# A local transformer beside a recurrent network: stage calls in a new order, PSUM copies split anew, recurrent hops by a table

## The chip, the cores and the metric

The kernel runs on the 8 cores of one Trainium2 chip, all with the same program. Two cores share a sequence: both compute the layers spoken of here in full, for 512 tokens, and the last layers split their queries. The time is that of the slowest core for one launch, in microseconds. Engines: TensorE (PE: matmul and transpose), VectorE (DVE), ScalarE (ACT), GpSimd (POOL), and SyncE (SP), which only issues transfers. They run each its own list of instructions in a fixed order, and wait for each other by semaphores.

## The reference, cut to what matters

The reference is a chain of four blocks of a network on float32 tokens with 128 features. Only block 1 is touched. Its two halves both start from the normalised stream, a recurrent network of two layers (`_L1_attn_ref`) and a local transformer of six (`_L1_ffn_ref`); the results are joined by a product of SiLU of the one with the other. A layer of the local transformer is

```
q, k, v = split(shift_tokens(x) @ Wqkv[i])             # 16 heads of 64
q = l2norm(q) * q_scale[i];  k = l2norm(k) * k_scale[i]
q = q*cos*scale + rotate_half(q)*sin*scale             # k with 1/scale
sim  = q . k * 8, masked; window of 32 with the 32 keys before it
x = (softmax(sim) @ v) @ Wo[i] + x
x = (a * gelu(gate)) @ W2[i] + b2[i] + x               # a, gate = split(LN(shift_tokens(x)) @ W1[i] + b1[i])
```

and the recurrent network, in each of its layers, has a time mix (a gated linear recurrence over tokens, computed here by levels of doubling size), and a channel mix (squared ReLU), each with a layer norm and a shift by one token.

## The kernel before, in words

`local_layers` issues both halves in one phase. The 512 tokens are four tiles of 128. A **unit** is one tile with half of its heads (8 of 16): 8 units in each of 6 layers, 48 in all. Each engine has one Python loop over **steps** `i`; in step `i` it issues stage `j` of unit `unit_at(i - j)`, so that up to six units are in flight, one stage apart. A layer begins every `PERIOD` = 11 steps, of which 8 take a new unit and 3 take none, since the first unit of a layer needs the finished first tile of the layer before. The feed-forward part works on whole tiles, `forward_at(i, j)`, from step 6 behind a tile's second unit.

A unit goes like this. `project`: q and k, two matmuls into PSUM banks 0 and 1. `square` (ScalarE), `sum_squares` (VectorE), `root_of_sum` (ScalarE: Relu, Ln, Exp, Square), `measure` and `refine` (VectorE), `normalise` twice (VectorE). `rope` on GpSimd multiplies each side by two tables (four instructions of 128x512), and `rope` on VectorE adds. TensorE turns queries and keys (`turn_queries`, `turn_keys`); they are copied out of PSUM. `values`: one matmul, a copy, and two or three SyncE transfers that lay the values out by window. `score`: 32 small matmuls. `mask_scores` and `find_maxima` (VectorE), `exponential` (ScalarE, 8 instructions, each with a sum), `total` (VectorE: the reciprocal of the sums), `finish_probs` (GpSimd, two multiplications), `turn_probs` in two parts with copies (TensorE and a copying engine), `weigh` (32 matmuls), `copy_context`. Behind a tile's two units come `project_out`, `residual`, and the feed-forward: `centre`, `square_centred`, `variance`, `fold_variances`, a root with the next unit's, `spread`, `scale`, `bias`, `up_gate`, `take_gate`, `gelu`, `up`, `gated`, `down`, `finish`.

PSUM is shared: bank 2 holds in turn the turned keys, the values and the context; bank 6 the turned queries and both parts of the turned probabilities; bank 3 all of the feed-forward; the recurrent network has bank 7.

What sets the order of work is the text of each engine's loop. Between stage calls stand four marks, `beside.reach(reached[i][q])` with q from 0 to 3. There an engine issues its part of the recurrent network up to a **hop** (a numbered stage, 89 for a layer, 186 in all; hops depend each on the one before, mostly across engines). The numbers come from `hops_reached`: at most one hop a mark, in all four marks of a step where at most 3 units were begun in the last 6 steps, in three of them with 4 or 5 units, in the last one with 6.

`Tables.need` (L583) issues a load of ScalarE's table where the function set that is wanted differs from the one held: Exp and Ln need one, GELU and Tanh another.

Lines in the profile that matter here: L768 `project`, L775 and L785 turned queries and keys, L795 values, L814 scores, L825 turned probabilities, L840 `weigh`, L852 `project_out`, L943 squares, L963, L970 and L976 ScalarE's copies (queries, values, first probabilities), L985 exponentials, L1004 GELU, L1044 `total`, L1063, L1068 and L1074 VectorE's copies (context, keys, second probabilities), L1097 `normalise`, L1105 VectorE's rope addition, L1114 mask, L1119 maxima, L1218 `finish_probs`, L1231 GpSimd's rope, L585 table loads, and lines from 1330 the recurrent network (L1509: one of its matmuls; L1596 and L1598: ScalarE's copies there).

Of the kernel before, what the change touches and what calls it, by code (L numbers as in the profile page):

```python
# [14 lines left out]
P = 128  # L15
# [486 lines left out]
REACH = 32  # L502
# [85 lines left out]

class Beside:
# [13 lines left out]
def hops_reached(steps, has_gelu, busy):  # L603

    reached, hop, waited = [], 0, 0
    for i in range(steps):
        row = []
        for q in range(4):
            wanted = i >= 1 and q >= (0 if busy(i) <= 3 else 1 if busy(i) <= 5 else 3)
            if wanted and hop in TANH_HOPS and not (q == 3 and has_gelu(i)) and waited < PATIENCE:  # L610
                waited += 1
                wanted = False
            if wanted:
                hop, waited = hop + 1, 0
            row.append(min(hop, ALL_HOPS))
        reached.append(row)
    return reached


def local_layers(nc, m, ins, w, scale_tables, for_attention, for_forward, tables, stream, middle, h, s_out):  # L620
# [35 lines left out]
    STEPS = PERIOD * F1_LAYERS + 8  # L656
# [11 lines left out]
    def forward_at(i, j):  # L668

        u = unit_at(i - j - 6)  # L670
        return u // 2 if u is not None and u % 2 else None

# [12 lines left out]
    for i in range(STEPS):  # L685
        root_before.append(steps_so_far)
        if unit_at(i) is not None or forward_at(i, 1) is not None:
# [4 lines left out]
    reached = hops_reached(STEPS, lambda i: forward_at(i, 2) is not None, lambda i: begun(i) - begun(i - 6))  # L692

    def columns(i):
        return slice(0 if unit_at(i) is not None else 16, 17 if forward_at(i, 1) is not None else 16)
# [5 lines left out]
    with phase(nc, "attention_loaded0 attention_loaded1 forward_loaded0 forward_loaded1 "  # L701
                   "qk_product qT_product kT_product v_product score_product pT_product pv_product out_product "
                   "squared logged rooted kT_copied qT_copied v_copied exp_done pT_copied context_copied "
                   "root_step unit_normed k_roped q_roped masked_step inverted resid_done rope_done probs_ready "
# [6 lines left out]
            root_step, unit_normed, k_roped, q_roped, masked_step, inverted, resid_done, rope_done, probs_ready,  # L711
# [16 lines left out]
        def _(sp):  # L728
            beside = Beside(recurrent[4](sp))
            fetch(sp, m, "recurrent0", recurrent_loads(m, ins))  # L730
            for u in range(U):
# [18 lines left out]
                beside.reach(reached[PERIOD * layer + n + 4][0])  # L750
# [4 lines left out]
        def _(pe):  # L755
            def project(u):
                t, half = place(u)
                layer = layer_of(u)
                if u % UNITS == 0:
                    attention_ready(pe, layer)  # L760
                if layer >= 1 and half == 0:

                    pe.wait_ge(down_added, UNITS // 2 * (layer - 1) + t + 1)
                tokens = stream[:, t * P:t * P + P]
                for i, name in enumerate(("q", "k")):
                    if u >= 1:
# [2568 lines left out]
```

## Time and profile before

| what | us |
|---|---|
| median of 3 runs (lowest to highest) | 1314.29 (1309.16 to 1319.47) |
| profiled execution, span of its slowest core (core 4) | 1303.4 |
| spans of all cores | 1292.4 to 1303.4 |
| in it, the phase of `local_layers` | 695, from 70 to 765 |
| in it, what follows | 538 |

The profile is of one execution. For that execution there is no other time than the span from its first to its last instruction, so differences are worked out on the span and compared with the median of the runs, 10.9 us above it. The busy shares of the page are means over the whole span; the phase of `local_layers` lies in slices 3 to 24 of the 40. Step borders are read from instructions that occur once in a step: `total` for VectorE, `normalise` for the begin of a unit. The first `normalise` of the six layers is at 78, 183, 310.5, 420.7, 536.4 and 655 us.

### The profile page before, as it was taken

How to read it: one execution, taken by the hardware profiler on the slowest of the kernel's cores; microseconds unless marked ns; L12 is line 12 of the kernel's file. 1: busy time of each engine (PE TensorE's matmuls, PEld its weight loads, DVE VectorE, ACT ScalarE, POOL GpSimd, SP SyncE). 2: the span in 40 equal slices, each digit the busy share in tenths (PEclk: the TensorE clock that was granted, in tenths of full speed). 3: DMA queues.
4: the chain of work that ended last, by engine and by line, in shares of the span. 5: the costliest groups of instructions: out<-in, count | busy, mean ns of one | idle time of the engine just before them, and what ended most of it. 6: DMA issues, size and time to landing. Idle time of an engine off the chain costs nothing. (4 is left out here: it accounts for less than half of the span.)

```text
span 1303.4 us, 22182 instructions; the slowest of 8 cores (1292.4 to 1303.4 us)
## 1 busy us (share of the span) xinstructions
PE 986.5 (76%) x7374; PEld 635.5 (49%) x7374; DVE 912.6 (70%) x2260; ACT 726.7 (56%) x1955; POOL 636.1 (49%) x507
## 2 busy tenths in 40 slices
PE   5457877888888788778888976777877665788765
PEld 2134555576556556556765664233434332646443
DVE  4568868877885897698689734799999996132112
ACT  1237764775867687467668843555555454244222
POOL 0446735664661674367357400488878887000000
PEclk9668997999998999699999976566566766687777
DMA  5012110311221031003201106000000000000000
GB/s 151 0 43 87 53 44 10 116 42 34 77 60 47 27 104 56 13 12 113 59 1 46 38 13 208 1 1 1 1 1 1 1 1 1 1 1 1 1 1 4
DMA packets 15807, 47.88 MB, mean 37 GB/s; under 512 B 2768, under 2 KB 3280, under 8 KB 14672
## 3 DMA queue, kind: packets, MB, share of 16 engines
q1 hardware_dynamic: 15696, 46.48, 11.4%
q8 instruction: 60, 0.98, 0.3%
q14 instruction: 51, 0.42, 0.1%
HBM read 28.25 MB, written 0.13 MB: 22 GB/s over the span
## 5 line engine op out<-in xcount | busy, mean ns | idle before, releaser
L1218 POOL TENSOR_TENSOR slabs<-slabs 128x384 f32<-128x384 f32 x96 | 93.9, 1000 | 180.9 <-DVE slabs L1044 180.8
L2167 POOL TENSOR_SCALAR slabs<-slabs 128x512 f32<-128x512 f32 x64 | 126.1, 1971 | 70.6 <-DVE slabs L2136 70.6
L985 ACT ACTIVATE slabs<-slabs 128x96 f32<-128x96 f32 x384 | 138.1, 361 | 16.2 <-DVE slabs L1119 16.0
L93 POOL TENSOR_TENSOR slabs<-slabs,constants 128x4 f32<-128x4 f32 (+3 forms) x22 | 19.9, 904 | 255.5 <-DVE slabs L2810 110.1
L1231 POOL TENSOR_TENSOR slabs<-slabs 128x512 f32<-128x512 f32 x96 | 123.0, 1310 | 18.1 <-DVE slabs L1097 11.8
L1978 PE MATMUL psum<-constants,slabs 128*128 128x128 f32 x288 | 68.5, 386 | 83.3 <-POOL slabs L2170 80.5
L1231 POOL TENSOR_TENSOR slabs<-slabs,weights 128x512 f32<-128x512 f32 x96 | 123.1, 1311 | 12.9 <-DVE slabs L1105 12.9
L1978 PEld LDWEIGHTS psum<-constants,slabs 128*128 128x128 f32 x288 | 45.2, 193 | 116.3 <-POOL slabs L2170 107.2
L2136 DVE MAX8 slabs<-annex 128x8 f32<-128x272 f32 x256 | 99.4, 430 | 0.0
L943 ACT ACTIVATE slabs<-psum 128x512 f32<-128x512 f32 x96 | 55.9, 593 | 57.6 <-PE psum L768 57.3
L1105 DVE TENSOR_TENSOR slabs<-slabs 128x512 f32<-128x512 f32 x96 | 83.2, 867 | 1.9 <-POOL slabs L1231 1.9
L2170 POOL TENSOR_TENSOR slabs<-slabs 128x512 f32<-128x512 f32 x64 | 81.3, 1271 | 5.3
L2141 DVE MATCH_REPLACE8 annex<-slabs,annex 128x272 f32<-128x272 f32 x192 | 80.5, 427 | 0.0
L585 ACT ACT_TABLE_LOAD x62 | 79.5, 1283 | 1.1
L1078 DVE TENSOR_REDUCE slabs<-slabs 128x8 f32<-128x512 f32 x96 | 62.0, 676 | 20.1 <-ACT slabs L943 20.0
L2061 ACT ACTIVATE slabs<-psum 128x512 f32<-128x512 f32 x72 | 42.0, 589 | 59.2 <-PE psum L1978 59.1
L985 ACT ACTIVATION_READ_ACCUMULATOR slabs<-slabs 128x1 f32 x384 | 71.7, 187 | 0.0
L825 PE MATMUL psum<-constants,slabs 128*96 128x128 f32 x384 | 62.9, 289 | 11.3 <-ACT slabs L976 3.9
L840 PE MATMUL psum<-slabs 96*64 96x64 f32 x1536 | 60.0, 236 | 6.5 <-issue 5.5
L1969 PE MATMUL psum<-slabs 8*128 8x512 f32 x128 | 62.2, 923 | 3.4 <-ACT slabs L2069 3.4
L768 PE MATMUL psum<-slabs 128*128 128x512 f32 x96 | 54.5, 696 | 12.1 <-DVE slabs L1097 6.6
L1097 DVE TENSOR_TENSOR slabs<-psum,slabs 128x512 f32<-128x512 f32 x96 | 61.7, 684 | 1.1
(459 smaller groups left out, 2510.3 us busy)
## 6 DMA issues: line engine op xcount, KB each, us to landing
slabs<-slabs SPq DMA_DIRECT2D x48, 192.0 KB, 2.5
slabs<-F1A SPq DMA_DIRECT2D x3, 2176.0 KB, 10.4
annex<-F1A SPq DMA_DIRECT2D x3, 2176.0 KB, 9.9
slabs<-slabs SPq DMA_DIRECT2D x48, 128.0 KB, 2.5
slabs<-S SPq DMA_DIRECT2D x4, 645.0 KB, 11.2
slabs<-slabs SPq DMA_DIRECT2D x36, 64.0 KB, 2.1
weights<-M SPq DMA_DIRECT2D x1, 2048.0 KB, 13.8
slabs<-F1F SPq DMA_DIRECT2D x3, 580.5 KB, 4.2
```

What stands on the lines that cost most here:

```text
L585: self.nc.scalar.preload_act_table_set(name)
L825: last = nc.tensor.transpose(ps[0:KEYS, 6, n * P:n * P + P], probs[u % 2][part][:, n, :], m.ident)
L985: last = nc.scalar.activation(probs[u % 2][n // 4][:, n % 4, :], masked[:, n, :], ACT.Exp, bias=shifts[:, n:n + 1], accum_out=denom[:, n:n ...
L1105: nc.vector.tensor_tensor(roped[:, at, :].rearrange("p h (s i) -> p h s i", s=2), cosines[:, at, :].rearrange("p h (s i) -> p h s i", s=2) ...
L1218: nc.gpsimd.tensor_tensor(own, own, scale, ALU.mult).then_inc(probs_ready, 1)
L1231: nc.gpsimd.tensor_tensor(out[:, at, :], normed[u % 2][:, side, :, :], table, ALU.mult).then_inc(rope_done, 1)
L1969: nc.tensor.matmul(score_bank(n), q[rows, h // 4, b * SEQ + t * P:b * SEQ + t * P + P], keys[rows, h // 4, cols(b)], start=True, stop=True ...
L1978: last = nc.tensor.transpose(turn_bank(n)[:, k * P:k * P + P], probs_of(g, j)[:, k * P:k * P + P], m.ident)
L2136: nc.vector.max(out, among).then_inc(picked[b], 1)
L2141: nc.vector.match_replace(out=among, in_to_replace=eight, in_values=among, imm_value=MASKED).then_inc(picked[b], 1)
L2167: nc.gpsimd.tensor_scalar(kept[n % 2], scores[slot], tops[:, slot, TOPK - 1:TOPK], None, ALU.is_ge).then_inc(kept_ready, 1)
L2170: nc.gpsimd.tensor_tensor(probs[j], probs[j], kept[n % 2], ALU.mult).then_inc(probs_ready, 1)
```

## The change

No arithmetic is changed. These things are:

- On all four engines the stage calls stand in a new order in the step. Scores go from the end of step j=2 to the head of step j=3, values from j=3 to the head of j=4. ScalarE issues the exponentials ahead of GELU instead of last, VectorE issues `total` of the same unit near the end of that step (before: at the head of the next), and the rope addition of the keys at the end of step j=1 instead of j=2 behind the mask. GpSimd does the queries' rope ahead of `finish_probs`.
- Copies out of PSUM: keys and context go to ScalarE, values and the first probabilities to VectorE.
- Hops come from a table, `HOPS_AT`, with 0 to 3 of them (of 184) at each mark of each step; `finish` issues the last two.
- TensorE's waits go through `Once`, which leaves out a wait already made; several look further back (`score` waits for the mask of the units begun by step i-4, `turn_probs`, `weigh`, `turn_queries` and `turn_keys` in like manner). Every feed-forward matmul names all users of bank 3.
- The semaphore of GpSimd's rope is split into one for queries and one for keys. The loop has 72 steps instead of 74; the last two were empty.

The core of the diff:

```diff
+HOPS_AT = (
+    "0100 3012 2100 0001 0300 0102 0321 0120 1001 1001 0000 0001 0103 0012 0010 0110 "
+    "0110 1001 0011 0001 1021 1200 0000 1102 2001 1110 2020 0020 2131 1001 0200 2011 "
+    "0110 0101 1202 0012 3211 1011 0011 1000 0000 1010 1002 0100 1100 1012 1011 1100 "
+    "0000 2110 2001 1000 1010 0101 1010 0110 1012 1010 0010 0020 0101 1011 0001 0001 "
+    "1102 0110 0210 0120 1100 2100 0020 1031 ")
...
 # TensorE
             for i in range(STEPS):
-                beside.reach(reached[i][0])
+                values(i - 4); spread(8); score(i - 3); centre(7)
                 project(i)
-                variance(1)
                 turn_queries(i - 2)
                 weigh(i - 5)
-                turn_probs(i - 4, 0)
+                reach 0; variance(7); up(9)
                 reach 1
-                up(3); up_gate(2); turn_keys(i - 2); project_out(0); down(3)
+                up_gate(8); turn_probs(i - 4, 0); turn_keys(i - 2); project_out(6)
                 reach 2
-                turn_probs(i - 4, 1); values(i - 3); score(i - 2)
+                down(9)
                 reach 3
-                spread(1); centre(0)
+                turn_probs(i - 4, 1)
 # ScalarE
-                reach 0; square_centred(1); copy_values(i - 4); bias(2); square 0, 1; copy_queries(i - 2)
+                square_centred(7); square 0; bias(8); reach 0; square 1; copy_queries(i - 2)
                 reach 1
-                root_of_sum; copy_probs(i - 4, 0)
+                copy_context(i - 5); root_of_sum
                 reach 2
-                gelu(2)
+                copy_keys(i - 2); exponential(i - 3); gelu(8)
                 reach 3
-                exponential(i - 3)
 # VectorE
                 reach 0
-                total(i - 4); mask_scores(i - 3); rope(i - 2, keys); fold_variances(1); sum_squares 0, 1; copy_context(i - 5)
+                mask_scores(i - 3); sum_squares 0; fold_variances(7); sum_squares 1; find_maxima(i - 3)
                 reach 1
-                take_gate(2); gated(3); find_maxima(i - 3); copy_keys(i - 2); measure
+                gated(9)
                 reach 2
-                refine; finish(3); residual(0)
+                copy_probs(i - 4, 0); take_gate(8); rope(i - 1, queries); measure; refine; finish(9); normalise 0; residual(6); normalise 1
                 reach 3
-                normalise 0, 1; rope(i - 1, queries); copy_probs(i - 4, 1); scale(1)
+                copy_probs(i - 4, 1); copy_values(i - 3); scale(7); total(i - 3); rope(i - 1, keys)
 # GpSimd
-                reach 0; finish_probs(i - 4); reach 1; rope(i - 1, queries); reach 2; rope(i - 1, keys); reach 3
+                rope(i - 1, queries); finish_probs(i - 4); reach 0, 1, 2; rope(i - 1, keys); reach 3
```

The loops are written here in short, one call a name with its unit; numbers alone in brackets are those of `forward_at`, which counted from 6 before and count from 0 after, so that `variance(1)` and `variance(7)` are the same step. `Once`, whole:

```python
def wait_ge(self, signal, count):
    if count > self.waited.get(signal.name, 0):
        self.engine.wait_ge(signal, count)
        self.waited[signal.name] = count
```

## Rows read from the trace of the kernel before

**Rows 1.** Page, part 1: busy us (share of span) xinstructions of each engine.
```profile
PE 986.5 (76%) x7374; PEld 635.5 (49%) x7374; DVE 912.6 (70%) x2260; ACT 726.7 (56%) x1955; POOL 636.1 (49%) x507
```

**Rows 2.** Busy time by stretch (start:end, length, engines, clock, DMA), changed phase and rest.
```profile
70.00:765.00 695.00, 569.69 (x5471) 397.83 (x5471) 539.33 (x1051) 473.71 (x1508) 382.55 (x330) 0.92 0.17 51
765.00:1303.00 538.00, 385.05 (x1844) 223.56 (x1844) 337.50 (x1144) 238.85 (x426) 237.32 (x159) 0.68 0.04 14
```

**Rows 3.** Same view: six dense stretches, then five drained ones and the tail.
```profile
78.00:144.00 66.00, 50.09 (x426) 29.02 (x430) 51.94 (x91) 43.02 (x143) 47.91 (x39) 0.87 0.19 57
183.00:267.00 84.00, 63.28 (x560) 44.50 (x564) 72.50 (x135) 51.34 (x159) 52.15 (x46) 0.88 0.15 52
310.50:377.00 66.50, 56.28 (x574) 38.25 (x573) 58.61 (x117) 48.99 (x161) 47.49 (x39) 1.00 0.18 57
420.70:489.40 68.70, 56.85 (x528) 36.75 (x531) 59.90 (x117) 51.04 (x162) 47.19 (x39) 1.00 0.20 62
536.40:615.00 78.60, 66.00 (x584) 48.18 (x588) 67.16 (x132) 48.83 (x158) 53.32 (x47) 0.85 0.15 48
655.00:721.00 66.00, 55.02 (x520) 36.92 (x520) 58.81 (x116) 48.54 (x152) 45.69 (x38) 0.97 0.08 23
...
144.00:183.00 39.00, 33.91 (x373) 23.42 (x361) 26.59 (x54) 30.51 (x95) 16.57 (x17) 1.00 0.19 57
267.00:310.50 43.50, 36.56 (x410) 30.20 (x402) 28.52 (x60) 27.37 (x95) 14.95 (x15) 0.88 0.18 52
377.00:420.70 43.70, 36.61 (x336) 26.20 (x337) 26.68 (x54) 31.24 (x93) 12.25 (x12) 0.88 0.17 51
489.40:536.40 47.00, 37.59 (x372) 25.38 (x372) 31.69 (x59) 32.36 (x98) 16.43 (x15) 0.89 0.16 48
615.00:655.00 40.00, 34.93 (x403) 28.18 (x395) 26.43 (x60) 26.87 (x90) 14.63 (x14) 0.91 0.19 56
721.00:765.00 44.00, 37.20 (x427) 28.96 (x425) 28.35 (x61) 30.16 (x103) 13.96 (x14) 0.96 0.13 37
```

**Rows 4.** Timeline of VectorE, full steps of layer 2: the reciprocals (start, us).
```profile
350.47 0.20 DVE L1044 RECIPROCAL slabs<-slabs 128x8 f32<-128x8 f32 x1 [1.75 <-ACT slabs L985]
...
359.67 0.19 DVE L1044 RECIPROCAL slabs<-slabs 128x8 f32<-128x8 f32 x1
...
368.15 0.19 DVE L1044 RECIPROCAL slabs<-slabs 128x8 f32<-128x8 f32 x1
```

**Rows 5.** Timelines of VectorE, then ScalarE, in a drained step.
```profile
389.64 0.20 DVE L1044 RECIPROCAL slabs<-slabs 128x8 f32<-128x8 f32 x1
...
392.62 0.94 DVE L1119 TENSOR_REDUCE slabs<-slabs 128x8 f32<-128x768 f32 x1
...
400.93 0.20 DVE L1044 RECIPROCAL slabs<-slabs 128x8 f32<-128x8 f32 x1 [4.46 <-ACT slabs L985]
...
392.30 1.28 ACT L585 ACT_TABLE_LOAD   x1
...
395.35 0.60 ACT L1596 ACTIVATE slabs<-psum 128x512 f32<-128x512 f32 x1 [0.78 <-PE psum L1509]
...
396.63 1.28 ACT L585 ACT_TABLE_LOAD   x1
397.93 0.37 ACT L985 ACTIVATE slabs<-slabs 128x96 f32<-128x96 f32 x1
```

**Rows 6.** Groups by line in 70 to 765 us: a recurrent matmul.
```profile
L1509 PE MATMUL psum<-slabs 128*128 128x512 f32 x12 | 6.4, 619 | 0.0
```

**Rows 7.** The rope addition: its group over the span, and its line's durations.
```profile
L1105 DVE TENSOR_TENSOR slabs<-slabs 128x512 f32<-128x512 f32 x96 | 83.2, 867 | 1.9 <-POOL slabs L1231 1.9
L1105 DVE TENSOR_TENSOR slabs<-slabs x96: 675/704/1792, 85.8 to 732.4; 128x512 f32<-128x512 f32 x96
```

**Rows 8.** Timelines of GpSimd and VectorE: multiplication pair and rope addition.
```profile
368.42 2.06 POOL L1218 TENSOR_TENSOR slabs<-slabs 128x384 f32<-128x384 f32 x2 [1.51 <-DVE slabs L1044]
...
369.09 0.71 DVE L1105 TENSOR_TENSOR slabs<-slabs 128x512 f32<-128x512 f32 x1
```

More of the change, by code:

```diff
@@ L600, in finish, with hops_reached @@
         self.reach(ALL_HOPS)
[L603 to L616, printed above, removed]
+HOPS_AT = (
[5 rows of a table added]
+def hops_reached():
+    reached, hop = [], 0
+    for row in HOPS_AT.split():
+        reached.append([])
+        for count in row:
+            hop += int(count)
+            reached[-1].append(hop)
     return reached
@@ L655, in local_layers @@
     U, TILES = ALL_UNITS, ALL_UNITS // 2
[L656 removed]
+    STEPS, VARIANCE = PERIOD * (F1_LAYERS - 1) + UNITS + 9, 7
     def unit_at(i):
@@ L755, in _ @@
         def _(pe):
+            once = Once(pe)
             def project(u):
@@ L1032, in _ @@
                 beside.reach(reached[i][3])
-                if (u := unit_at(i - 3)) is not None:
-                    tables_of.need(EXP_SET)
-                    exponential(u)
             beside.finish()
@@ new lines, in _ @@
+                beside.reach(reached[i][2])
+                if (u := unit_at(i - 4)) is not None:
+                    copy_probs(u, 0)
+                if (f := forward_at(i, 8)) is not None:
+                    take_gate(f)
+                if (u := unit_at(i - 1)) is not None:
+                    rope(u, 0, q_roped)
+                if i in event_of:
+                    measure(i)
+                    refine(i)
+                if (f := forward_at(i, 9)) is not None:
+                    finish(f)
@@ L1209, in _ @@
+                if (u := unit_at(i - 1)) is not None:
+                    rope(u, 1, k_roped)
             beside.finish()
@@ L1222, in rope @@
                 layer = layer_of(u)
-                if u % UNITS == 0 and layer >= 1 and side == 0:
-                    pool.wait_ge(tables_scaled, layer)
                 at = slice(8 * side, 8 * side + 8)
                 pool.wait_ge(unit_normed, 2 * u + side + 1)
+                if u % UNITS == 0 and layer >= 1:
+                    pool.wait_ge(tables_scaled, layer)
                 if u >= 1:
@@ L1296 @@
 DECAY_HOP, LEVEL_HOP, GROUP_NORM_HOP, SECOND_NORM_HOP, CHANNEL_HOP = 21, 38, 58, 70, 78
-TANH_HOPS = {LAYER_HOPS * layer + hop for layer in range(2) for hop in (10, 12, 18, 32, 34, 86)}
-PATIENCE = 0
 RECURRENT_SIGNALS = ("n_mean n_centred n_squared n_var n_raised n_root n_spread n_normed r_difference xxx_ready mix_product mix_done "
```

341 lines of the change are left out of this document (178 added, 163 removed).

## The prediction

> **What bounds the kernel now.** I read the engine shares of the whole span first [rows 1]: no engine is above 76%, so no engine as such is the bound, and the mean has to be cut up. The busy time in stretches comes next [rows 2]. The changed phase (local transformer with the recurrent network beside it) runs from 70 to 765 us: 695 us, with TensorE busy 570 and VectorE 539. What follows, 538 us, is not touched, nor are the 70 us ahead.
>
> The phase cut by layer shows two kinds of stretches [rows 3]. A *dense* one goes from the first normalise of a layer to its eighth; a *drained* one from there to the first of the next layer, four steps of which three take no new unit. The six dense ones last 66.0+84.0+66.5+68.7+78.6+66.0 = 429.8 us with VectorE busy 368.9 (86%). The five drained ones between layers last 39.0+43.5+43.7+47.0+40.0 = 213.2 us; VectorE is busy 139.9 of them (66%), TensorE 179.6 (84%). The tail, 721 to 765, takes 44. The six dense, the five drained, the tail and 8 us at the start make the 695.
>
> In full steps VectorE is the bound: from one reciprocal (the first thing in its step) to the next it takes 9.20 and 8.48 us [rows 4], and between them its timeline has next to no idle time. In drained steps it is a chain. From reciprocal to reciprocal there it takes 11.29 us, and VectorE's last 4.46 us are a wait for ScalarE's exponentials [rows 5]. The maxima that these need were done at 393.56. ScalarE was then in a table load (392.30) and GELU, went through two recurrent pieces with a wait of 0.78, loaded the other table and began the exponentials at 397.93, 4.37 us late. The reader is to see that these 4.4 us are an order, not work.
>
> **The change part by part.**
>
> *Exponentials ahead of GELU.* ScalarE's step now does root, keys, exponentials, then GELU; the reciprocal stands at the end of VectorE's step instead of the head of the next. In the step of [rows 5] the chain becomes mask 0.9, maxima 0.94, exponentials 3.0, reciprocal 0.2, one rope addition 0.7: about 6 us with the gaps, 7.3 if a table load lies in it, against 11.29. The chain can thus give up 4 us in such a step, but TensorE then becomes the limit of the stretch. The five stretches hold 179.6 us of it. Hops (stages of the recurrent network) in their steps 8 to 10 fall from 50 to 32 by the new table. A matmul hop issues two instructions of 0.62 [rows 6], overlapped about 1.0, and about half of the hops are TensorE's, so a hop is 0.5: 18 x 0.5 = 9 off, 170 left. At 95% filled that is 179 us: **-34**. The ends: TensorE at 97%, 175 (-38), and nothing, 213 (0), should the wait only change hands. I take the near end, as the wait is visible and its cause is moved.
>
> *Dense stretches.* Steps 0 to 7 of the six layers get 127 hops against 122: 5 more at some 0.7 of VectorE in half of them, about 2 us, which makes 371. Their filling is 86% now; full steps show 97% or more can be had [rows 4]. What can raise it: scores go from the end of a step to the head of the next, values from a step earlier to just there; TensorE's waits look back several units instead of one, so it may run ahead; VectorE gets its scores, squares and maxima first. I take a third of the way, 90%: 371/0.90 = 412, **-17**. Ends: 371/0.97 = 382 (-47) and 0.
>
> *Tail.* The last nine steps take 25 hops in place of 14. Eleven hops at 0.5 of TensorE and as much of the answering engine are 11 us if nothing covers them, 0 if the draining units do; TensorE is busy 37.2 of 44 there [rows 3], so some will show: **+6**. Two empty last steps vanish and cost nothing today.
>
> *Copies out of PSUM.* ScalarE gives up values and first probabilities and takes keys and context; VectorE the reverse. Each keeps three per unit, of 512 columns each: 0. The cover is only of place: keys and context are now ScalarE's, so TensorE's bank 2 (values, context, keys in turn) hangs on ScalarE's order. Behind a late key transpose ScalarE queues the exponentials; a rival below.
>
> *Table loads.* Walking both orders through the rule "load where the set differs", ScalarE loads 62 times before and 56 after: 6 x 1.28 [rows 5] = 7.7 us of an engine with 30% to spare, inside the first two terms.
>
> *POOL and the queues.* POOL does the queries' tables before finishing the probabilities. Queries wait for a normalise that VectorE has done before it reaches the reciprocal, so 2.5 us of POOL work fits ahead: 0. Splitting the rope semaphore removes only order already held. SP's moves follow the values' copy, now VectorE's and at the end of the step; the context product reads them one step later as before, with three transfers of 0.5 to 0.6 us issue each: 0 unless VectorE's end slips past it.
>
> *Contention.* The addition of VectorE in the rope takes 0.675 at its fastest, 0.704 in the median, 1.792 at worst, 0.867 in the mean [rows 7]: 96 x 0.19 = 18 us are paid now. The keys' addition moves from behind the mask to directly behind the reciprocal, which also releases POOL's multiplication of the probabilities. In the timeline that multiplication pair takes 2.06 us when the addition (0.71) falls into it [rows 8], so there POOL paid and VectorE did not. I take 0; ends: -18 (all at the fastest) and, if each of the 48 keys' additions has to wait out a multiplication, some +40.
> The Trainium skill ("SBUF — State Buffer", section "SBUF: two separate sides") speaks against this placing: VectorE with two SBUF inputs and GpSimd lock a shared port for a whole instruction, first come first served, and the loser blocks. By that rule who starts first in the new pair decides between my 0 and the upper end.
>
> Sum: -34 -17 +6 = **-45 us** on the profiled execution's 1303.4 us span, 1258. The median of the runs shown, 1314.3, stands 10.9 above that span; the same 45 off it gives **1269 us**. For this kernel some 1% (13 us) is what a measurement can tell from no change: 1301 and 1327 are the borders.
>
> **The rivals.**
>
> *Forecast, 55%:* 1250 to 1290.
>
> *All engines decouple, 17%.* The longer look-back lets TensorE run ahead everywhere, and both kinds of stretches fill to 97%: -47 -38 and no tail cost, 1229; half way 1244. For it: VectorE's full steps; against: by which stages meet in a step, TensorE is loaded in steps 0, 5, 7 and 9 of a layer, VectorE in 3 to 7, and an order written out can borrow only about a step.
>
> *The wait changes hands, 13%.* In drained steps TensorE (84%) or the serial hops hold the step as before once the exponentials are early; only the dense term's lesser half is left and the tail eats it: 1305 to 1314. For it: hops are serial whatever the order. Against: 4.46 us at one place.
>
> *Slower: exponentials behind the key transpose, 9%.* ScalarE copies the keys directly ahead of the exponentials, and TensorE turns keys only behind context product, up, gate and first probabilities; VectorE waits for the exponentials at its step's end, with the keys' addition and the next mask behind. VectorE has some 7 us between maxima and that point (gate, copies, rope, norms); exponentials take 3. It decides from the point where keys are turned over 3 us behind the maxima. Each us beyond costs VectorE one in each of the 36 steps that have both, and the gains above, which rest on the same order, do not come: 0.67 us late is 1314 + 24, 1338. Against: TensorE's work ahead of the keys, started at the step's head, takes about 9 us, about where VectorE ends its maxima plus 2.
>
> *The port, 6%.* As worked out under contention: VectorE pays up to 40 for the keys' additions, 30 of them in view: 1269 + 30, 1299. The page named there is its rule.
>
> **The numbers.** Likeliest: 1269. Range 1232 to 1312: left out are a quarter of the decoupled case (4%), the slower case (9%) and the last of the unchanged one (4%). Faster by over 1%: 55 + 17 + half of the port's 6, 75%, and one more from the spread of the unchanged case, 76%. Within 1%: the rest of these two, 14%, after one that the unchanged case gives to the other side. Slower: 9 + 1, 10%.
>
> **What would show it.** In the changed profile the phase should last 650 us. Drained stretches of 35 to 36 us; VectorE's wait at the reciprocal for the exponentials (4.46 us in the step shown) in tenths of a us; ScalarE's loads 56 in this phase; TensorE over 90% in drained stretches; dense stretches some 3 us shorter each; the tail 50. Wrong if the reciprocal's wait grows or the exponentials wait for nothing but a keys' copy that waits for TensorE (slower case), if the rope addition's mean goes above 1.1 us (port), or if drained stretches keep 42 us with TensorE waiting for VectorE (hands changed). A change in the 538 us behind would be outside this account.

## The result, and the profile after

| | before | after |
|---|---|---|
| median of 4 runs each, same chip (lowest to highest) | 1312.14 (1309.16 to 1319.47) | 1224.82 (1219.53 to 1232.03) |
| ratio, 95% interval | | 0.9344 (0.9309 to 0.938) |
| span of the slowest core, profiled execution | 1303.4 | 1219.7 |

The kernel is 6.6% faster. The forecast was 1269 with a range down to 1232, so the sign was right and the size was about half of what came: 45 us forecast, 87 measured, beyond the range by 7 us. In some executions of any of these kernels the cores of one die show a lower granted clock and the time is some per cent longer; all medians and ratios here leave these out.

Here are the first lines of the page of the kernel after, and groups of its part 5 (busy us, mean ns of one | idle before).

```profile
span 1219.7 us, 21860 instructions; the slowest of 8 cores (1215.4 to 1219.7 us)
...
PE 946.8 (78%) x7374; PEld 612.2 (50%) x7374; DVE 921.6 (76%) x2260; ACT 717.2 (59%) x1949; POOL 648.9 (53%) x507
...
L585 ACT ACT_TABLE_LOAD x56 | 71.8, 1283 | 1.0
L1131 DVE TENSOR_TENSOR slabs<-slabs 128x512 f32<-128x512 f32 x96 | 88.6, 923 | 0.2 <-POOL slabs L1259 0.2
```

Against [rows 1] TensorE is busy 40 us less for the same 7374 matmuls; ScalarE has six instructions fewer, all table loads; the other counts are equal. To see where the time left, cut the phase as before. These are the stretches of the kernel after, in order of time: dense, drained, dense and so on (start:end length; PE, PEld, DVE, ACT and POOL busy; granted clock, DMA share, GB/s). The granted clock is a mean over the stretch: 1.00 is 2.4 GHz throughout, and a lower value means that part of the stretch ran at 1.2 GHz. The second last is the tail, the last what follows the phase.

```profile
76.30:138.50 62.20, 51.06 (x417) 29.26 (x417) 56.40 (x90) 42.77 (x133) 51.49 (x41) 0.92 0.20 60
138.50:169.70 31.20, 30.11 (x367) 22.78 (x367) 25.55 (x53) 26.65 (x100) 14.52 (x14) 1.00 0.24 72
169.70:249.80 80.10, 62.99 (x553) 44.77 (x551) 74.71 (x134) 52.87 (x163) 53.49 (x45) 0.89 0.17 54
249.80:281.70 31.90, 29.62 (x375) 23.45 (x374) 27.16 (x55) 25.73 (x90) 15.39 (x15) 1.00 0.24 70
281.70:350.10 68.40, 60.32 (x580) 42.22 (x579) 61.55 (x122) 48.58 (x152) 49.76 (x39) 0.95 0.16 55
350.10:384.10 34.00, 31.61 (x361) 22.95 (x360) 27.21 (x55) 29.46 (x102) 12.58 (x12) 1.00 0.22 66
384.10:450.50 66.40, 59.94 (x529) 38.67 (x528) 59.49 (x115) 48.46 (x153) 49.07 (x40) 0.95 0.19 64
450.50:481.70 31.20, 30.63 (x366) 22.80 (x365) 25.14 (x53) 27.11 (x97) 14.66 (x14) 1.00 0.25 72
481.70:558.70 77.00, 60.06 (x556) 42.46 (x555) 72.68 (x134) 51.12 (x154) 55.17 (x45) 0.93 0.14 49
558.70:589.50 30.80, 28.87 (x367) 22.82 (x366) 26.85 (x54) 26.89 (x100) 15.13 (x15) 1.00 0.25 73
589.50:649.30 59.80, 53.85 (x563) 38.30 (x562) 56.77 (x116) 48.16 (x153) 48.56 (x38) 1.00 0.09 26
649.30:709.40 60.10, 49.95 (x511) 38.21 (x508) 38.48 (x89) 40.52 (x123) 15.73 (x15) 0.97 0.09 28
709.40:1219.70 510.30, 361.68 (x1786) 207.80 (x1786) 332.02 (x1126) 231.32 (x410) 237.11 (x159) 0.71 0.04 14
```

The phase really ends where ScalarE loads the table for the closing SiLU. Of ScalarE's timeline, that load in the kernel before, then in the kernel after:

```profile
787.64 1.28 ACT L1789 ACT_TABLE_LOAD   x1 [5.86 <-issue]
```

```profile
709.42 1.28 ACT L1815 ACT_TABLE_LOAD   x1 [6.85 <-issue]
```

The forecast had put this end at 765, 22 us too early. With the true one, the tail and the rest of the kernel before read:

```profile
721.00:787.60 66.60, 51.22 (x484) 40.83 (x482) 33.89 (x79) 37.70 (x118) 13.96 (x14) 0.83 0.09 25
787.60:1303.40 515.80, 371.03 (x1786) 211.69 (x1786) 331.95 (x1126) 231.32 (x410) 237.32 (x159) 0.69 0.04 14
```

So the 83.7 us of the span divide like this. Before is [rows 3], with the tail as just shown.

| part | before | after | difference | forecast |
|---|---|---|---|---|
| ahead of the first normalise | 78 | 76 | -1.5 | 0 |
| six dense stretches | 429.8 | 414.0 | -16 | -17 |
| five drained stretches | 213.4 | 159.0 | -54 | -34 |
| tail | 66.8 | 60.1 | -7 | +6 |
| what follows | 515.8 | 510.3 | -5.5 | 0 |

The drained stretches hold nearly two thirds of the gain. They now last 31 to 34 us with TensorE busy 150.8 of 159.1 (95%), at a granted clock of 1.00 throughout. VectorE's timeline in the third of them shows reciprocals without a wait, 8.94 and 10.25 us apart, where [rows 5] had 11.29 with 4.46 of wait:

```profile
360.49 0.19 DVE L1076 RECIPROCAL slabs<-slabs 128x8 f32<-128x8 f32 x1
...
369.43 0.20 DVE L1076 RECIPROCAL slabs<-slabs 128x8 f32<-128x8 f32 x1
...
379.68 0.19 DVE L1076 RECIPROCAL slabs<-slabs 128x8 f32<-128x8 f32 x1
```

VectorE's waits over the whole span say the same (line <- whom it waited for: us in total, times, longest). Of the kernel before, the reciprocal, `take_gate` and `fold_variances`:

```profile
DVE slabs L1044 <- ACT slabs L985: 29.5, 14, 4.5
...
DVE slabs L1138 <- PE psum L880: 15.9, 15, 2.2
DVE slabs L1123 <- PE psum L869: 15.5, 12, 3.4
```

Of the kernel after, the same three in the order fold, gate, reciprocal:

```profile
DVE slabs L1149 <- PE psum L884: 13.6, 14, 1.6
...
DVE slabs L1164 <- PE psum L905: 1.5, 1, 1.5
...
DVE slabs L1076 <- ACT slabs L1016: 1.3, 4, 0.4
```

Of the exponentials' 29.5 us 1.3 are left, and of the gate's 15.9, of which the forecast had said nothing, 1.5. All of VectorE's waits on lines of the transformer add up, in this view, to 155 us before and 70 after; the phase is 78 us shorter.

### The profile page after: what moved, and what is told of

It reads as the page before. It is cut to its first block and busy times, and to the rows that moved or that the text cites. A ratio compares the mean times of both kernels' runs of the same rounds, so it can differ in the third digit from the quotient of the medians.

```text
span 1219.7 us, 21860 instructions; the slowest of 8 cores (1215.4 to 1219.7 us)
## 1 busy us (share of the span) xinstructions
PE 946.8 (78%) x7374; PEld 612.2 (50%) x7374; DVE 921.6 (76%) x2260; ACT 717.2 (59%) x1949; POOL 648.9 (53%) x507
## 5 line engine op out<-in xcount | busy, mean ns | idle before, releaser
L1259 POOL TENSOR_TENSOR slabs<-slabs 128x512 f32<-128x512 f32 x96 | 130.8, 1385 | 57.8 <-DVE slabs L1123 57.3
L1259 POOL TENSOR_TENSOR slabs<-slabs,weights 128x512 f32<-128x512 f32 x96 | 131.2, 1392 | 43.9 <-DVE slabs L1123 40.5
L1246 POOL TENSOR_TENSOR slabs<-slabs 128x384 f32<-128x384 f32 x96 | 90.6, 963 | 82.1 <-DVE slabs L1076 81.9
L2004 PE MATMUL psum<-constants,slabs 128*128 128x128 f32 x288 | 65.8, 374 | 87.5 <-POOL slabs L2196 84.7
L1131 DVE TENSOR_TENSOR slabs<-slabs 128x512 f32<-128x512 f32 x96 | 88.6, 923 | 0.2 <-POOL slabs L1259 0.2
L2196 POOL TENSOR_TENSOR slabs<-slabs 128x512 f32<-128x512 f32 x64 | 81.3, 1270 | 5.3
L1100 DVE COPY slabs<-psum 96x512 f32<-96x512 f32 x96 | 65.2, 679 | 11.1 <-PE psum L838 10.8
L585 ACT ACT_TABLE_LOAD x56 | 71.8, 1283 | 1.0
L838 PE MATMUL psum<-constants,slabs 128*96 128x128 f32 x384 | 59.8, 279 | 14.4 <-DVE slabs L1100 8.9
L1995 PE MATMUL psum<-slabs 8*128 8x512 f32 x128 | 59.0, 856 | 2.9 <-ACT slabs L2095 2.7
```

Source lines behind the costliest of these rows:

```text
L585: self.nc.scalar.preload_act_table_set(name)
L1100: nc.vector.tensor_copy(turned[0:KEYS, 4 * part:4 * part + 4, :], PT).then_inc(pT_copied, 1)
L1131: nc.vector.tensor_tensor(roped[:, at, :].rearrange("p h (s i) -> p h s i", s=2), cosines[:, at, :].rearrange("p h (s i) -> p h s i", s=2) ...
L1246: nc.gpsimd.tensor_tensor(own, own, scale, ALU.mult).then_inc(probs_ready, 1)
L1259: nc.gpsimd.tensor_tensor(out[:, at, :], normed[u % 2][:, side, :, :], table, ALU.mult).then_inc(keys_scaled if side else queries_scaled, 1)
L2004: last = nc.tensor.transpose(turn_bank(n)[:, k * P:k * P + P], probs_of(g, j)[:, k * P:k * P + P], m.ident)
```

## The experiments

Each run is one of the two kernels with one thing altered, two in the rows that say so. The phase is counted from 70 us to the table load of SiLU, cut as above, on the slowest core of the profiled execution. Times are medians; the last four rows are one execution each. The runs were spread over several chips, so two kernels are best compared by their ratios to the kernel before, which ran beside each. Between the eight cores of one execution the dense and the drained totals differ by up to 10 us (by 4 and 0 in the kernel after), so smaller differences in these columns are not read. What changed shows in the columns of the phase; the last section says why not in the time.

| kernel | time | ratio to before (interval) | phase | dense | drained | tail |
|---|---|---|---|---|---|---|
| before | 1311 to 1315 | | 717.6 | 429.8 | 213.4 | 66.8 |
| after | 1224.8 | 0.934 (0.931 to 0.938) | 639.4 | 414.0 | 159.0 | 60.1 |
| new order, old hop rule | 1270.5 | 0.965 (0.960 to 0.969) | 673.1 | 412.4 | 186.9 | 66.3 |
| old order, new hop table | 1320, 1322 (two runs) | none | 728.3 | 449.1 | 196.3 | 74.8 |
| after, GELU first again | 1271.4 | 0.966 (0.961 to 0.971) | 677.5 | 433.5 | 171.8 | 65.3 |
| before, exponentials first | 1314.5 | 0.999 (0.995 to 1.003) | 723.8 | 429.3 | 220.2 | 66.7 |
| after, hops at other marks | 1256.9 | 0.958 (0.954 to 0.961) | 664.5 | 428.3 | 166.0 | 63.7 |
| after, old hop rule with a cap | 1262.5 | 0.962 (0.959 to 0.966) | 669.6 | 408.3 | 188.7 | 64.9 |
| after, four copies back | 1259.0 | 0.958 (0.954 to 0.963) | 661.5 | 425.3 | 165.4 | 63.6 |
| after, reciprocal at the head | 1232.2 | 0.939 (0.935 to 0.943) | 640.3 | 411.8 | 159.6 | 61.6 |
| after, values on ScalarE | 1240.6 | 0.945 (0.941 to 0.949) | 647.2 | 409.5 | 169.0 | 61.7 |
| after, first probabilities on ScalarE | 1238.5 | 0.943 (0.940 to 0.946) | 640.5 | 416.9 | 156.4 | 61.2 |
| before, scores a step later | 1308.1 | 0.994 (0.990 to 0.998) | 719.0 | 432.6 | 215.6 | 64.7 |
| the same, exponentials first | 1308.4 | 0.993 (0.989 to 0.997) | 716.4 | 425.0 | 220.2 | 64.9 |
| after, hops behind | 1437 | | 845.8 | 357.8 | 151.9 | 58.4 |
| before, hops behind | 1466 | | 872.3 | 356.9 | 175.6 | 63 |
| before, hops behind, exponentials first | 1467 | | 870.2 | 353.1 | 179.0 | |
| after, hops behind, GELU first | 1471 | | 880.2 | 373.7 | 167.4 | |

In the four last kernels the phase holds the hops alone at its end.

### Order and table apart

The kernel after with the old rule, and the kernel before with the new table:

```
-    reached = hops_reached()                      # HOPS_AT
+    reached = hops_reached(STEPS, lambda i: forward_at(i, 8) is not None, lambda i: begun(i) - begun(i - 6))
```

> The changed kernel with its hops placed by the old rule (at most one a mark, none in marks 0 to 2 of steps with six units in flight). The changed kernel took 1224.8 us, the kernel before 1312. Theory O (the order of the stages carries the gain, the table little): 1224 to 1240, drained stretches stay at 31 to 35 us. Theory H (the hop table carries the gain of the drained stretches, since fewer serial hops stand in them): 1260 to 1280, drained stretches back at 40 us or more.

> The kernel before with the new hop table alone. Theory O: 1295 to 1315, drained stretches still 40 us or more with VectorE waiting at the reciprocal for the exponentials. Theory H: 1250 to 1275, drained stretches at some 34 us.

The order alone shortens the phase by 44.5 us. The table alone makes it longer, by 10.7. Together they take 78.2 off: on the new order the same table is worth 33.7. By stretches the order gives dense -17 and drained -27; the table on the new order gives dense +2, drained -28 and tail -6, on the old order dense +19, drained -17 and tail +8. What the table is worth depends on the order that it stands in. Neither theory held whole: the order alone gave theory H's time, 1270.5, but with drained stretches of 37 us each, not 40; and the table alone in the old order was slower than either had it.

The first dense stretch of the old order with the new table lasts 77.7 us, with VectorE busy 51.5 (66%) and TensorE 57.7 (74%); before it took 66.0, VectorE at 79% [rows 3]:

```profile
78.10:155.80 77.70, 57.74 (x418) 31.52 (x418) 51.51 (x93) 47.24 (x144) 48.36 (x40) 0.85 0.16 48
```

### The exponentials' place alone

```
                 beside.reach(reached[i][2])
+                exponential(u)                    # unit_at(i - 3)
                 gelu(f)
                 beside.reach(reached[i][3])
-                exponential(u)
```

> The kernel before with the exponentials put ahead of GELU and of the hops of mark 3, nothing else. If their place alone makes the drained stretches long: 1280 to 1290, these stretches at 36 to 38 us. If the place of the other stages does (scores, values, first copies): 1300 to 1315.

> The changed kernel with ScalarE's exponentials put back behind GELU and the hops of mark 3. My forecast's first term (exponentials late behind GELU, hops and table loads make the drained step long) wants the drained stretches 5 to 7 us longer each, 1255 to 1265. Rival (the exponentials' place matters little because VectorE no longer needs them at the head of its step, the look-back gives the room): under 10 us, 1225 to 1235.

In the old order this move is worth nothing (ratio 0.999), as the second theory had it; the drained stretches do not shrink (220.2 against 213.4 on the slowest core, 217 against 213 in the median of the cores). In the new order taking it back lengthens the phase by 38 us, 20 in dense and 13 in drained stretches, and the time by some 42 by the ratios, more than the 30 to 40 expected. So the move is needed, and is not enough. VectorE's waits show why. First the old order with the exponentials first (`fold_variances`, `sum_squares`, reciprocal), then the new order with GELU first (reciprocal, fold):

```profile
DVE slabs L1123 <- PE psum L869: 28.0, 17, 3.5
DVE slabs L1078 <- ACT slabs L943: 26.6, 26, 3.2
...
DVE slabs L1044 <- ACT slabs L985: 6.1, 6, 3.2
```

```profile
DVE slabs L1076 <- ACT slabs L1016: 32.1, 16, 3.5
...
DVE slabs L1149 <- PE psum L884: 7.8, 8, 1.6
```

In the old order the reciprocal's wait falls by 23 us (29.5 to 6.1), and the fold's grows by 12.5 (15.5 to 28.0) and the squares' by 7 (20.0 to 26.6). The wait changed hands. In the new order the same move takes 31 us off the reciprocal (32.1 to 1.3) and puts 6 on the fold (7.8 to 13.6).

### Where the hops stand

The table's count of hops in each step stays, but they are spread over the marks from the last one back; then the old rule with at most two hops in each of steps 8, 9 and 10 of a layer:

```
+        for n in range(sum(int(count) for count in row)):
+            counts[3 - n % 4] += 1
```

```
+            if wanted and i % 11 in (8, 9, 10) and i < 55 and sum(c > b for b, c in zip([before] + row, row)) >= 2:
+                wanted = False
```

> The changed kernel; each step keeps its number of hops from the new table, but they are spread as the old rule would (one a mark, the last marks first) instead of at the table's marks. Theory N (the number of hops in a step sets the gain: a serial hop is a long chain in a short step): 1224 to 1240. Theory M (their exact marks do, since a hop at a mark where its forerunner is late holds the stage calls behind it): 1250 to 1270, as with the old rule (1270).

> The changed order with the old rule for hops, but at most 2 hops in each of the three unit-less steps of a layer; the 20 that are left over go to the last nine steps (34 there). Theory N: the drained stretches fall from 187 (old rule) to some 160 us, at 1.4 us a hop, the tail grows by 20 to 28 us, together about 1265. Theory M: the drained stretches stay above 175 us and the sum is 1270 to 1290.

Other marks inside the same steps lengthen the phase by 25 us: 14 in dense stretches, 7 in drained ones, 4 in the tail. The time, 1256.9, is the one that theory M had, but of the 28 us that the table won in drained stretches 21 stay. The cap left the drained steps with fewer hops and gained nothing there (188.7 against 186.9 uncapped); its sum, 1262.5, is near theory N's 1265, but with drained stretches as theory M had them. Its fifth drained stretch takes 41.9 us with TensorE at 84%, at a granted clock of 0.90, where the kernel after takes 30.8. In its five drained stretches TensorE was busy 13 us less with hops than uncapped (23 against 36), but 10 us more with the transformer's own matmuls (148 against 138), at a mean granted clock of 0.92 against 0.98 on these cores:

```profile
565.00:606.90 41.90, 35.40 (x392) 27.89 (x392) 33.40 (x69) 25.33 (x93) 18.82 (x19) 0.90 0.19 54
```

So fewer hops alone do not give the table's gain, and in drained stretches its exact marks give only a quarter of it. The rest comes with which hops stand in these steps, and how many; the cap also shifts which ones those are, so the two are not parted. The 20 hops more that this kernel leaves for the tail cost nothing there (64.9 us against 66.3).

### Without hops beside

```
-    reached = hops_reached(...)
+    reached = [[0] * 4 for _ in range(STEPS)]     # all 186 hops behind the last step
```

> The changed order with all hops behind the transformer's last step instead of beside it. It shows what the transformer takes alone and what a hop takes alone. If the drained steps are long only through hops: five drained stretches of some 26 us, dense ones as now. If a hop takes 1.2 us or more alone, the 186 add 220 us or more behind.

> The order of before with all hops behind the last step. If the order of the stages by itself makes the drained stretches long, they stay 6 us and more longer each than those of the changed order without hops; if both orders are alike without hops (within 2 us a stretch), the difference comes from how hops and stages mesh.

> The kernel before with the exponentials ahead of GELU, and all hops behind the last step. Without hops the drained stretches of the old order take 175.6 us in all, those of the new one 151.9. If GELU and its table loads ahead of the exponentials are what the old order loses there: 155 to 160. If not: 172 to 176.

> The changed order with the exponentials put back behind GELU, and all hops behind the last step. If the place of the exponentials makes the difference by itself, without hops: drained stretches 165 to 176 us against 151.9. If it matters through the hops alone (with hops it cost 47 us in all): 152 to 156.

Alone, a drained stretch of the new order takes 30 us, not the 26 expected. The two orders differ by 4.7 us in each, between the two theories. Exponentials first does not help the old order without hops (179.0 against 175.6 on the slowest core, 176.4 against 175.6 in the median of the cores: none of the 15 to 20 us that one theory had), and GELU first costs the new order 15 us there (10 in the median of the cores), so part of that move's worth is there without any hop.

The hops alone, in the new order's kernel, run from 645 to 915.8 us: 270.8 / 186 = 1.46 us each. The transformer alone takes 575 us in the new order and 601.4 in the old. The difference to the full phase is what the hops cost beside it: 717.6 - 601.4 = 116 us before, 639.4 - 575 = 64 after. By kind of stretch:

| | hops in drained | cost | each | hops in dense | cost | each |
|---|---|---|---|---|---|---|
| before | 70 | 38 | 0.54 | 102 | 73 | 0.71 |
| old order, new table | 39 | 21 | 0.53 | 119 | 92 | 0.77 |
| new order, old rule | 70 | 35 | 0.50 | 101 | 55 | 0.54 |
| after, old hop rule with a cap | 50 | 37 | 0.74 | 101 | 51 | 0.50 |
| after, hops at other marks | 39 | 14 | 0.36 | 119 | 71 | 0.59 |
| after | 39 | 7 | 0.18 | 118 | 56 | 0.48 |

The hops are counted at VectorE's marks between the two normalises that bound a stretch. A drained stretch is four steps long (8, 9, 10 and step 0 of the next layer), so these are not the 50 and 32 of the forecast, which counted steps 8 to 10 only. Read it by columns. In dense stretches both orders take the same 357 us without hops; the new order's 16 us there come from hiding hops better. In drained stretches the new order is 24 us shorter without any hop, hides hops hardly better (0.50), and the table then takes their number from 70 to 39 and makes the remaining ones nearly free. In the tail the 25 hops of the new table cost 60.1 - 58.4 = 1.7 us.

The third drained stretch of the kernel after, hops behind; the same of the kernel before, hops behind; the same of the new order with the old rule:

```profile
315.70:346.60 30.90, 27.71 (x347) 21.50 (x346) 24.55 (x51) 24.73 (x92) 12.58 (x12) 0.94 0.26 72
```

```profile
322.00:357.30 35.30, 29.73 (x352) 22.98 (x350) 24.79 (x51) 25.84 (x90) 13.30 (x13) 0.90 0.21 63
```

```profile
357.60:398.30 40.70, 35.54 (x363) 25.25 (x362) 29.85 (x58) 29.67 (x100) 12.53 (x12) 0.92 0.19 55
```

The hop-free old order also shows how the exponentials' wait changes hands. Timelines of VectorE, then ScalarE, in a drained step of the kernel before with hops behind and the exponentials first:

```profile
342.31 0.16 DVE L1124 TENSOR_SCALAR slabs<-psum 128x1 f32<-128x1 f32 x1 [2.30 <-PE psum L870]
...
338.96 1.28 ACT L585 ACT_TABLE_LOAD   x1
340.26 0.99 ACT L1005 ACTIVATE slabs<-slabs 128x128 f32<-128x128 f32 x3
341.15 0.26 ACT L992 ACTIVATE slabs<-psum 128x128 f32<-128x128 f32 x1
```

GELU and its table load now stand between ScalarE and the squares of the centred tile (L992) at the head of its next step. TensorE's variance matmul (L870) needs them, and `fold_variances` (L1124) waits 2.30 us for it. The reciprocal's wait in that step fell from 3.01 to 0.94, and the drained stretches together are no shorter.

### The copies, the reciprocal, the scores

Four PSUM copies back on their old engines, at about their old places; one each back alone; the reciprocal at the head of the next step (the keys' rope addition stays where the change put it); and in the old order the scores moved to the head of the next step, alone and with the exponentials:

```
+                copy_values(u); ... copy_probs(u, 0)    # ScalarE: head of the step; where the keys' copy was
+                copy_context(u); ... copy_keys(u)       # VectorE: ahead of the maxima; behind take_gate
```

```
+                total(u)                                # VectorE: unit_at(i - 4), first in the step
```

```
+                score(i, u)                             # TensorE, kernel before: unit_at(i - 3), first in the step
```

> The changed kernel with the old split of the copies out of PSUM: values and first probabilities on ScalarE (at the head of its step, and ahead of the exponentials), context and keys on VectorE (ahead of the maxima, and behind the gate). Each engine has the same number of copies. If the split is worth nothing by itself, as I forecast: 1225 to 1232. If keys and context belong with ScalarE because VectorE's step is the full one and waits for TensorE in it: 1240 to 1260, most of it in dense stretches.

> The changed kernel with the copy of the values on ScalarE (head of its step) instead of VectorE: VectorE keeps two copies a unit, ScalarE gets four. Where VectorE is the bound of the dense stretches (busy 92% there, ScalarE 70%), 48 x 0.6 = 29 us of its work go, and 10 to 25 us of time: 1200 to 1215. If ScalarE's order holds the values back (they wait behind its last step's GELU, TensorE's product for context waits on them): 1230 or more.

> The changed kernel with the copy of the first probabilities on ScalarE, ahead of the keys, instead of VectorE. Same sum as for the values: 1200 to 1215 if VectorE's work bounds the dense stretches; 1225 or more if ScalarE then starts its exponentials late.

> The changed kernel with the reciprocal moved from near the end of VectorE's step, ahead of the keys' rope addition, to the head of its next step, behind that addition. If VectorE's wait for the exponentials stands there anyway: within 5 us of 1225. If GpSimd's probabilities come one addition later and TensorE's turn behind them waits: 1230 to 1245. The rule of a shared port (the addition against the probabilities' multiplication that the reciprocal releases) gives a gain instead: 1205 to 1220, the addition's mean down from 0.92 to 0.75.

> The kernel before with the scores moved from the end of TensorE's step to the head of the next (with the waits that this place needs), nothing else. In the old order the exponentials alone moved nothing, so something else holds the drained step. If it is that scores come last in TensorE's step and the mask first in VectorE's: 1290 to 1305. If that is covered: 1308 to 1320.

> Both together in the kernel before: late scores and exponentials ahead of GELU. If the two are one chain (scores, mask, maxima, exponentials) of which each part alone is covered by the other: 1275 to 1290, which is most of the 45 us that the whole new order gives with the old hop rule. If the gain is in the finer order of all engines: 1300 or more.

All four copies back lengthen the phase by 22 us, 11 in dense and 6 in drained stretches, and the time to 1259.0, as the second theory had it. Since the copies also change their place in each step, this prices split and places together. The values alone lengthen the phase by 8 us (dense stretches 4 less, drained ones 10 more), where less work on VectorE was to bring a gain. The first probabilities alone leave the phase as it is (640.5 against 639.4), and yet the time is 1238.5; in the profile that lies where no line was altered, so that its time fits the second theory says nothing of the cause:

```profile
710.50:1236.20 525.70, 392.00 (x1786) 220.07 (x1786) 332.00 (x1126) 231.86 (x410) 237.49 (x159) 0.64 0.04 14
```

The reciprocal's place moves the phase by 1 us, which is nothing, and the gain that the rule of a shared port promised did not come. Later scores in the old order give 0.6%, with the exponentials first 0.7%: covered, and not one chain. No single move that was tried in the old order brings more than that. Of the single moves taken out of the new one, the exponentials' costs 38 us of the phase and the values' 8, the reciprocal's and the first probabilities' 1 each; the four copies together cost 22. The longer look-back of TensorE's waits and `Once`, the split semaphore and the places of `variance`, `centre` and `spread` were not tried alone, so what else makes the new order better stays open. No variant beat the changed kernel.

## Why the prediction was right or wrong

**The bound, right.** The phase was in two kinds of stretches with two limits, the tail apart, and most of the gain came where a visible wait stood in drained steps. The reciprocal's wait fell from 29.5 to 1.3 us, the loads are 56, TensorE is 95% busy in drained stretches.

**Drained stretches, -34 forecast, -54 measured: the term that was mis-sized.** The form of the sum held: TensorE is the limit there, filled to 95%, and 150.8/0.95 is 159. What failed is TensorE's work that was put into it, "a hop is 0.5: 18 x 0.5 = 9 off, 170 left". It was not 9 us that went but 29 (179.6 to 150.8), by two pieces; both are worked out from the traces by line.

First, the hops. The price was about right, the number was not: 18 counts steps 8 to 10, and the stretch that the forecast had cut holds step 0 of the next layer too. By the marks 31 hops leave it (70 to 39). TensorE's recurrent matmuls in the five stretches fall from 184 to 83, and their busy time from 41 to 20 us: 21 off, 0.5 to 0.6 of TensorE for each hop.

Second, the clock, which the forecast had at nothing. The transformer's own matmuls in these stretches were busy 146 us before and 135 after. In the first stretch the granted clock is 1.00 in both kernels [rows 3], and there they take the same, 27.5 and 27.4 us; in the other four it rose from between 0.88 and 0.91 to 1.00, and there lie the 11 us. (The two pieces add up to more than 29, as hops and transformer overlap on TensorE.) Two groups of the transformer by line in the first drained stretch, before and then after (busy, mean ns):

```profile
L840 PE MATMUL psum<-slabs 96*64 96x64 f32 x128 | 4.6, 225 | 1.2 <-issue 1.2
...
L814 PE MATMUL psum<-weights,slabs 64*64 64x96 f32 x96 | 2.7, 249 | 0.0
```

```profile
L851 PE MATMUL psum<-slabs 96*64 96x64 f32 x128 | 4.6, 225 | 0.2 <-DVE slabs L1094 0.2
...
L825 PE MATMUL psum<-weights,slabs 64*64 64x96 f32 x96 | 2.7, 249 | 0.0
```

And `weigh` in the second one, where the clock was 0.88 before and 1.00 after:

```profile
L840 PE MATMUL psum<-slabs 96*64 96x64 f32 x128 | 6.3, 271 | 0.2 <-issue 0.2
```

```profile
L851 PE MATMUL psum<-slabs 96*64 96x64 f32 x128 | 4.6, 224 | 0.4 <-DVE slabs L1094 0.4
```

The kernel before shows it between its own cores as well: in the first drained stretch the transformer's matmuls are busy 27.5 us on five cores with a clock of 1.00 and 30.3 to 30.6 on three with 0.92. Why the clock rose in the kernel after was not tried.

The split between order and table failed with it. The forecast gave the order 25 us (213 to 179, less 9 for hops) and the table 9. Measured: the order 27 with the old rule and 24 without hops, the table 28. The 39 hops that stay also cost less in time, 0.18 us each against 0.50 under the old rule.

**The exponentials as the cause, half right.** The forecast laid the order's gain to this one move. Taken back it costs 13 us in drained stretches (10 to 15 without hops), half of what the order gives there, and 20 in dense ones, which the forecast had not given it. Alone in the old order it gives nothing, and there the rival in which the wait changes hands is what happened, with `fold_variances` as its new holder. In the new order the fold's wait grows by 6 us only (7.8 to 13.6). TensorE takes the variance there behind scores, projection, queries and context product, and not second in its step; that this is what keeps the fold's wait short is argued from the code, not shown by a run.

**Dense, -17 forecast, -16 measured, by two errors.** VectorE's busy time was to be 371 at 90%; it is 381.6 of 414.0, 92%. Some 8 us of its work only crossed the border from drained stretches (139.9 to 131.9 there), since by the marks the dense ones hold 16 hops more and not 5; 5 are the rope addition's. And the gain was laid to earlier scores and a longer look-back; the runs show that without hops the two orders are alike, and that the 16 us are hops better hidden.

**Tail, +6 forecast, -7 measured.** The eleven more hops cost nothing: the 25 of the table cost 1.7 us together, the 14 of the kernel before 3.8 (66.8 against 63 without hops). The order by itself took off the rest (63 to 58.4). The price of a hop in a draining pipeline was taken from TensorE's busy share, which does not tell whether the waits between hops fit under the units. In the old order the same table does cost 8 us here. The end of the phase was placed 22 us early besides, so a third of the tail stood in the "untouched" part.

**Copies, 0 forecast, 22 us of the phase measured, together with their places.** "Each keeps three per unit, of 512 columns each: 0" counted the engines' time and left out the place in the step, which the forecast itself had called the only cover.

**Port, 0 forecast, right.** The rope addition's mean rose from 867 [rows 7] to 923 ns, under the 1.1 us named as the sign. But it is 834 with the old hop rule and the same new placing, and again 923 with the reciprocal moved away, so the placing is not what moves it. The Trainium skill ("SBUF — State Buffer", section "SBUF: two separate sides") has a VectorE instruction with two SBUF inputs and a GpSimd one lock the shared port for a whole instruction. The trace agrees that now and then one waits: the longest addition takes 1.774 us against a median of 0.692, and every addition over 1.2 us, 16 before and 21 after, begins while a GpSimd instruction runs. The sum of the additions changed by 5 us.

**Table loads and POOL, right.** 56 loads of 1283 ns. With the queries' rope ahead of `finish_probs`, TensorE's waits for GpSimd's probabilities add up to 2.9 us, against 3.3 before.

**The rest, 0 forecast, -5.5 measured** with the same instructions; see the last section.

**The slower rival** (exponentials behind the key transpose) did not occur: the reciprocal waits 1.3 us in all. **The rival that came nearest** is the one in which all engines decouple. Its 1229 rested on 47 us in dense stretches, 38 in drained ones and no tail cost. That its total is within 5 us of the result is luck, its parts are not right: dense stretches fill to 92% instead of 97%, and the drained ones end 16 us below this rival's 175, since it kept the same 170 us of TensorE.

## What to carry to other kernels

An engine's busy time in a stretch is a floor only for the work that will still stand there, and at the clock that it had. Split it by whose lines it is: here 41 of 180 us were hops, of which 21 left, and the transformer's own matmuls fell from 146 to 135 us because the clock rose to 1.00. Count what moves between the same two borders that the stretch was cut by. A chain of small dependent stages run beside a pipeline costs by its place as well as by its work: here 0.18 to 0.77 us for one, and 1.46 alone, and the table that won 34 us of the phase on one order lost 11 on the other. Price an order as a whole, and test it by removing single moves from the new one as well, since a move may show nothing alone in the old one.

## What the runs showed of the hardware that was not expected

Code that no edit touched took different times. The 1786 matmuls behind the phase, with VectorE busy 332.0, ScalarE 231.3 to 231.9 and GpSimd 237.1 to 237.5 us every time, took 515.8 us at a mean granted clock of 0.69 (before), 510.3 at 0.71 (after) and 525.7 at 0.64 (first probabilities on ScalarE); TensorE was busy 371.0, 361.7 and 392.0. These are the slowest cores, and the same spread stands between the cores of one execution. Of the kernel with the first probabilities on ScalarE, core 3 behind its phase:

```profile
709.20:1219.00 509.80, 368.87 (x1786) 211.95 (x1786) 330.76 (x1126) 228.95 (x407) 238.74 (x159) 0.69 0.04 13
```

Its eight cores take 509 to 526 us there, those of the kernel after 510 to 511. Since the time is that of the slowest core, differences of 5 to 15 us between variants of this kernel can lie there, and the phase has to be read by itself. What sets the clock granted there was not tried.
